# Third normalisation, projections and first bias banks as one pipeline by chunk, in a two-layer kernel on one core

**Profiler page.** How to read it: one execution, slowest core, us unless ns; L and a number is a source line. 1 busy time by engine, 2 the same in 40 slices (tenths; PEclk the granted TensorE clock), 3 DMA queues, 4 the chain that set the end, 5 groups by cost and what they waited for, 6 DMA issues and landing times.

```text
span 928.2 us, 22599 instructions
## 1 busy us (share of the span) xinstructions
PE 807.5 (87%) x8710; PEld 552.5 (60%) x8710; DVE 587.2 (63%) x1613; ACT 375.0 (40%) x730; POOL 268.7 (29%) x267
## 2 busy tenths in 40 slices
PE   5766989999958889999999999998999899999940
PEld 4543556666635446566566565655566688988940
DVE  8567676666788887786876877778557322222218
ACT  3592122222223205355254462655654344444423
POOL 2660000000264601010110201203776434444430
PEclk9887999999979957999999999999999999999975
DMA  5700141427123860141332413312231457777736
GB/s 159 293 1 1 39 161 40 159 101 242 41 105 112 239 190 18 47 117 31 99 71 70 105 29 98 67 32 57 61 91 50 156 154 217 222 218 220 223 116 216
DMA packets 107827, 108.37 MB, mean 117 GB/s; under 512 B 48892, under 2 KB 93644, under 8 KB 106796
## 3 DMA queue, kind: packets, MB, share of 16 engines
q1 hardware_dynamic: 103196, 97.82, 36.4%
q0 software_dynamic: 4544, 9.35, 2.9%
HBM read 82.15 MB, written 44.78 MB: 137 GB/s over the span
## 4 chain that ended last, share of the span: by engine, by line
PE 57%; DVE 19%; DMA 6%; issue 5%; ACT 5%; POOL 5%; SPq 2%; POOLq 0%; DVEq 0%
PE bank L1949 7%; PE bank L2169 6%; PE bank L2179 6%; PE bank L1783 5%; PE bank L1794 5%; PE bank L1795 5%; PE bank L1889 4%; DVE sb_arena L1379 4%; PE bank L1841 4%; DMA expert_results<-sb_arena 3%; PE bank L1867 3%; DVE sb_arena L1369 2%; PE bank L1921 2%; PE bank L2088 2%; DVE sb_arena L1371 2%
## 5 line engine op out<-in xcount | busy, mean ns | idle before, releaser
L1379 DVE TRANSPOSE_TENSOR_REDUCE sb_arena<-bank 128x16 f32<-128x512 f32 x192 | 120.3, 684 | 25.7 <-PE bank L1889 24.6
L938 ACT ACTIVATE sb_arena<-bank 128x512 f32<-128x512 f32 x192 | 99.2, 602 | 50.1 <-PE bank L1889 50.1
L1026 ACT ACTIVATE sb_arena<-bank,sb_arena 128x256 f32<-128x256 f32 x156 | 65.3, 471 | 95.2 <-PE bank L2169 94.4
L779 POOL DMA_INDIRECT expert_results<-sb_arena x78 | 74.8, 960 | 89.5 <-DVE sb_arena L1638 77.0
L895 ACT ACTIVATE sb_arena<-bank 128x512 f32<-128x512 f32 x64 | 38.1, 597 | 145.2 <-PE bank L1795 145.2
L1783 PEld LDWEIGHTS bank<-sb_arena 128*128 128x128 f32 x512 | 68.1, 196 | 42.7 <-issue 25.0
L1783 PE MATMUL bank<-sb_arena 128*128 128x128 f32 x512 | 70.6, 282 | 11.6 <-DVE sb_arena L1211 11.6
L2169 PE MATMUL bank<-sb_arena 128*128 128x256 f32 x312 | 77.5, 392 | 3.3 <-DVE sb_arena L1634 2.7
L2179 PE MATMUL bank<-sb_arena 128*128 128x128 f32 x624 | 75.9, 275 | 0.0
L1211 DVE TENSOR_TENSOR sb_arena<-sb_arena,bank 128x512 f32<-128x512 f32 x64 | 43.6, 684 | 50.6 <-ACT sb_arena L895 50.3
L1273 DVE SCALAR_TENSOR_TENSOR sb_arena<-bank,sb_arena 128x128 f32<-128x128 f32 x256 | 71.7, 343 | 2.2 <-PE bank L1783 2.2
(11 more groups left out here) (264 smaller groups left out, 1368.3 us busy)
## 6 DMA issues: line engine op xcount, KB each, us to landing
sb_arena<-in_w SPq DMA_DIRECT2D x39, 578.0 KB, 4.0
dispatched_rows<-in_padding SPq DMA_DIRECT2D x8, 2064.0 KB, 9.7
sb_arena<-dispatched_rows SPq DMA_DIRECT2D x39, 129.0 KB, 2.3
sb_arena<-q_parts SPq DMA_DIRECT2D x8, 512.0 KB, 5.8
sb_arena<-k_parts SPq DMA_DIRECT2D x8, 512.0 KB, 7.2
context_rel<-sb_arena SPq DMA_DIRECT2D x256, 8.0 KB
sb_arena<-expert_results SPq DMA_DIRECT2D x16, 256.0 KB, 6.0
q_parts<-sb_arena SPq DMA_DIRECT2D x24, 128.0 KB, 2.5
```

The source lines that it names most:

```text
L779: nc.gpsimd.indirect_dma_start(yD[:, :], bass.IndirectOffsetOnAxis(ap=rid[:, k, r:r + 1], axis=0), YS[:, k, r, :], None).then_inc(s_yo[k], 16)
L938: nc.scalar.activation(dst, src, ACT.Exp).then_inc(s_ex, 1)
L1379: v.tensor_reduce(dst.rearrange("p h b -> p (h b)"), bank[r % RING][:, :].rearrange("p (b c) -> p b c", c=32), AX, ALU.max, apply_transpos ...
```

**Starting point.**

- time, median of 3: 936.47 us
- profiled execution: own time: 930.02 us
- profiled execution: span: 928.2 us
- mean granted TensorE clock: 0.925
- TensorE busy: 807.5 us (87%)
- VectorE busy: 587.2 us (63%)
- ScalarE busy: 375.0 us (40%)
- GpSimd busy: 268.7 us (29%)
- DMA packets, bytes: 107827, 108.37 MB

**Reference program.**

```python
x = x + gb * _L0_ffn_ref(h, ...)                # layer 0 experts, 8 of them, computed densely
mod = (_silu(L1_c) @ L1_wmod).reshape(L1_c.shape[0], 6, 1, -1)
sa, ca, ga, sb, cb, gb = (mod[:, i] for i in range(6))
...
h = _layernorm(x, axis=-1) * (1 + ca) + sa      # the third normalisation
# _L1_attn_ref(h, ...): 16 heads of 8, rotary, relative positions, causal
q, k, v = shape(h @ w_q.T), shape(h @ w_k.T), shape(h @ w_v.T)
q = _apply_rotary_interleave(q, cos, sin) / sqrt(8)
k = _apply_rotary_interleave(k, cos, sin)
scores = einsum('bhqd,bhkd->bhqk', q, k) + einsum('bhqd,qkd->bhqk', q, rel)
attn = softmax(where(causal, scores, -1e18))
ctx = einsum('bhqk,bhkd->bhqd', attn, v) + einsum('bhqk,qkd->bhqd', attn, rel)
x = x + ga * (ctx @ w_o.T)
```

**Modification.** The weights and tables of the projections (Wqkv, ropes, rel0, relv) get a place of their own in SBUF and are loaded ahead of the experts' work; the load of the gates moves behind the stores of chunk 3. The square roots are taken for chunks 0 to 4 at once, and then for each chunk; ScalarE normalises instead of VectorE. The transposes go to banks 6 and 7, and run two chunks ahead of the projections. VectorE takes the last statistics behind the rotary work of chunk 0. Behind each of the projections of chunks 4 to 7 two of the first pair's bias banks are made. The stored tiles HI, LO and VT have three slots instead of two, and the value tile's ones are set by GpSimd at the start of the experts.

```diff
@@ memory, and early loads (SyncE)
+QS = 3
+QD = 7
-        HI = R.take(4 * CH, BF16).rearrange("p (s w n) -> p s w n", s=2, w=2)
+        HI = R.take(2 * QS * CH, BF16).rearrange("p (s w n) -> p s w n", s=QS, w=2)
...
+            for dst, src in ((Wqkv[:, :, :], A["wqkv"]), (ropes[:, :, :], A["ropes"]), (rel0[:, :], A["rel0"]),
+                             (relv[:, :], A["rel0r"])):
+                sp.dma_start(dst, src).then_inc(s_wp, 16)
@@ stores (SyncE)
-                sp.wait_ge(s_v, c + 1)
-                k = c % 2
+                k = c % QS
...
+                sp.wait_ge(s_v, c + 1)
                 sp.dma_start(vD[c * CH:(c + 1) * CH, :].rearrange("(t p) n -> p t n", p=P),
                              VT[:, k, :, :]).then_inc(s_qst[k], 16)
...
+                if c == 3:
+                    sp.wait_ge(s_r0, NC)
+                    sp.dma_start(GATE[:, :, :, :].rearrange("p g b f -> p (g b f)"),
+                                 gD[2:4].rearrange("g b f -> (g b f)").partition_broadcast(P)).then_inc(s_gld, 16)
@@ ScalarE
-            layer_norm(2)
-            for c in range(NC):
-                k = c % 2
-                if c >= 2:
-                    act.wait_ge(s_qst[k], 16 * 7 * (c // 2))
+            def third_deviations(lo, hi):
+                act.wait_ge(s_mv, 2 * NC + hi)
+                ts = slice(lo * TPC, hi * TPC)
+                nc.scalar.activation(SD[:, ts], MV[:, ts, 1], ACT.Sqrt, bias=epsc[:, :]).then_inc(s_sd, 1)
+
+            def normalise3rd(c):
+                act.wait_ge(s_nbm, 2 + NC + (1 if c < 5 else c - 3))
+                wait(act, s_tr, 2 * NC + c - 1)
+                for T in range(c * TPC, (c + 1) * TPC):
+                    ins = nc.scalar.activation(XN[:, c % 2, T % TPC, :], X[:, T, :], ACT.Identity,
+                                               scale=RSTD[:, T:T + 1], bias=NB[:, T:T + 1])
+                ins.then_inc(s_xn, 1)
+
+            def features3rd(c):
+                act.wait_ge(s_tr, 2 * NC + c + 1)
+                for x in range(2):
+                    b = 2 * c + x
+                    ins = nc.scalar.activation(hT[:, b * S:(b + 1) * S], third_bank(c)[:, x * S:(x + 1) * S],
+                                               ACT.Identity, scale=MOD[:, 1, 1, b:b + 1], bias=MOD[:, 1, 0, b:b + 1])
+                ins.then_inc(s_hT, 1)
+
+            def high_parts(c):
+                k = c % QS
+                if c >= QS:
+                    act.wait_ge(s_qst[k], 16 * QD * (c // QS))
                 for w, src in ((0, QR), (1, KR)):
                     act.wait_ge(s_rot, 5 * c + 5) if w else act.wait_ge(s_qr, c + 1)
-                    nc.scalar.copy(HI[:, k, w, :], src[:, k, :]).then_inc(s_hi, 1)
+                    nc.scalar.copy(HI[:, k, w, :], src[:, c % 2, :]).then_inc(s_hi, 1)
+
+            third_deviations(0, 5)
+            normalise3rd(0)
+            normalise3rd(1)
+            for c in range(NC):
+                if c < 3:
+                    third_deviations(c + 5, c + 6)
+                features3rd(c)
+                if c + 2 < NC:
+                    normalise3rd(c + 2)
+                if c:
+                    high_parts(c - 1)
+            high_parts(NC - 1)
@@ VectorE (rotated(c) is the body of the loop over chunks before, with slot c % QS)
+                        if last and j == 2 * NC - 1:
+                            third_scales(0, 5)
...
-                    statistics0(NC - 1)
+            def third_scales(lo, hi):
+
+                dve.wait_ge(s_sd, 2 * NC + (1 if hi == 5 else hi - 4))
+                ts = slice(lo * TPC, hi * TPC)
+                link(v.reciprocal(RSTD[:, ts], SD[:, ts]))
+                v.scalar_tensor_tensor(out=NB[:, ts], in0=MV[:, ts, 0], scalar=-1.0, in1=RSTD[:, ts],
+                                       op0=ALU.mult, op1=ALU.mult).then_inc(s_nbm, 1)
...
-            normalise(2)
-            dve.wait_ge(s_wp, 16 * 4)
-            link(v.memset(VT[:, :, :, :], 1.0))
...
-            bias_out(0, 0, range(BG))
+            dve.wait_ge(s_wp, 16 * 4)
+            dve.wait_ge(s_vt, 1)
+            for c in range(NC):
+                rotated(c)
+                if c == 0:
+                    statistics0(NC - 1)
+                if c < 3:
+                    third_scales(c + 5, c + 6)
+                if c >= 4:
+                    bias_out(0, 0, range(2 * c - 8, 2 * c - 6))
             pair_maxima(0, 0)
@@ TensorE
+            def third_transposes(c):
+                pe.wait_ge(s_xn, 2 * NC + c + 1)
+                if c < 2:
+                    pe.wait_ge(s_acc[0], E * NC - 1 + c)
+                else:
+                    pe.wait_ge(s_hT, 2 * NC + (c - 1 if c < 6 else c))
+                for t in range(TPC):
+                    ins = nc.tensor.transpose(third_bank(c)[:, t * P:(t + 1) * P], XN[:, c % 2, t, :], ident[:, :])
+                ins.then_inc(s_tr, 1)
...
-            for g in range(BG):
-                relative_scores(0, 0, g)
+            third_transposes(0)
+            third_transposes(1)
+            pe.wait_ge(s_wp, 16 * 4)
+            for c in range(NC):
+                queries_keys_values(c)
+                if c + 2 < NC:
+                    third_transposes(c + 2)
+                if c == 4:
+                    pe.wait_ge(s_tab, 16 * 8)
+                    pe.wait_ge(s_tb, 1)
+                if c >= 4:
+                    for g in range(2 * c - 8, 2 * c - 6):
+                        relative_scores(0, 0, g)
             pe.wait_ge(s_rot, 5 * NC)
             pe.wait_ge(s_v, NC)
             pair(0, 0, first=True)
```

More of the change, by code:

```diff
@@ L174, in build @@
         R = Region(dense_base)
[L175 to L178, removed]
         RT_1 = R.take(2 * CH).rearrange("p (s n) -> p s n", s=2)
         RT_2 = R.take(2 * CH).rearrange("p (s n) -> p s n", s=2)
-        QR = R.take(2 * CH).rearrange("p (s n) -> p s n", s=2)
-        KR = R.take(2 * CH).rearrange("p (s n) -> p s n", s=2)
-        HI = R.take(4 * CH, BF16).rearrange("p (s w n) -> p s w n", s=2, w=2)
-        LO = R.take(4 * CH, BF16).rearrange("p (s w n) -> p s w n", s=2, w=2)
-        VT = R.take(2 * TPC * H * VW).rearrange("p (s t n) -> p s t n", s=2, t=TPC)
-        before_attention = max(R.at, scan_end, moe0_end)
+        assert R.at <= scan_end
+        before_attention = max(scan_end, moe0_end)
         R = Region(0)
@@ L212, in build @@
         attn_end = R.at
+        R = Region(attn_end)
+        Wqkv = R.take(5 * D).rearrange("p (w n) -> p w n", w=5)
+        ropes = R.take(4 * S).rearrange("p (w t) -> p w t", w=4)
+        rel0 = R.take(1)
+        relv = R.take(HD)
+        QR = R.take(2 * CH).rearrange("p (s n) -> p s n", s=2)
+        KR = R.take(2 * CH).rearrange("p (s n) -> p s n", s=2)
+        HI = R.take(2 * QS * CH, BF16).rearrange("p (s w n) -> p s w n", s=QS, w=2)
+        LO = R.take(2 * QS * CH, BF16).rearrange("p (s w n) -> p s w n", s=QS, w=2)
+        VT = R.take(QS * TPC * H * VW).rearrange("p (s t n) -> p s t n", s=QS, t=TPC)
         R = Region(attn_end)
@@ L327, in build @@
         s_v = sem("s_v")
-        s_qst = [sem("s_qst0"), sem("s_qst1")]
+        s_qst = [sem(f"s_qst{k}") for k in range(QS)]
+        s_vt = sem("s_vt")
         s_r0 = sem("s_r0")
@@ L408, in norm_bank, with third_bank @@
             return bank[5 + c if c < 2 else c % 2 if c < 7 else 7]
+        def third_bank(c):
+            return bank[6 + c % 2 if c < 6 else 7]
         def hidden_bank(c):
@@ L481, in _ @@
                     padding(e)
[L483 to L488, removed]
             def load_pair(i, k):
@@ L498, in _ @@
                 sp.wait_ge(s_lo, 2 * (c + 1))
-                sp.wait_ge(s_v, c + 1)
-                k = c % 2
+                k = c % QS
+                cols = slice(c * CH, (c + 1) * CH)
                 for w, dst, parts in ((0, qD, (HI, HI, LO)), (1, kD, (HI, LO, HI))):
                     for r, src in enumerate(parts):
-                        sp.dma_start(dst[:, HD * r:HD * (r + 1), c * CH:(c + 1) * CH], src[:, k, w, :]
-                                     ).then_inc(s_qst[k], 16)
+                        sp.dma_start(dst[:, HD * r:HD * (r + 1), cols], src[:, k, w, :]).then_inc(s_qst[k], 16)
+                sp.wait_ge(s_v, c + 1)
                 sp.dma_start(vD[c * CH:(c + 1) * CH, :].rearrange("(t p) n -> p t n", p=P),
@@ L507, in _ @@
                 if c == 1:
-                    sp.wait_ge(s_qst[0], 16 * 7)
+                    sp.wait_ge(s_qst[0], 16 * QD)
                     sp.wait_ge(s_tab, 16 * 8)
                     load_pair(0, 0)
-            for k in range(2):
-                sp.wait_ge(s_qst[k], 16 * 7 * NC // 2)
+                if c == 3:
+                    sp.wait_ge(s_r0, NC)
+                    sp.dma_start(GATE[:, :, :, :].rearrange("p g b f -> p (g b f)"),
+                                 gD[2:4].rearrange("g b f -> (g b f)").partition_broadcast(P)).then_inc(s_gld, 16)
+            for k in range(QS):
```

(38 more changed lines are left out.)

**Estimate beforehand.** VectorE was taken to bound the kernel where the change acts, after a hole between two stages. The terms were 15 us for the stretch plus 1 for the clock, less 0.5 for slow matmuls: 921 us, range 914.5 to 928.5.

**Effect.** The kernel now needs 1.5% less time.

| | before | after |
|---|---|---|
| median of the timed runs | 936.4 us (929.5 to 936.57, 4 runs) | 918.21 us (916.28 to 920.17, 4 runs) |
| ratio | | 0.985, 95% interval 0.9818 to 0.9881 |
| profiled execution: own time, span | 930.02, 928.2 us | 918.26, 916.4 us |
| mean granted clock | 0.925 | 0.935 |
| VectorE busy, ScalarE busy | 587.2, 375.0 us | 576.4, 387.7 us |

The kernel is faster by 1.2 to 1.8%, 11 to 17 us, with 14 us in the middle. The two medians differ by 18.2 us and the two spans of the profiled executions by 11.8.

A forecast was written before the change was run, and what follows sets the result against it.

The forecast's parts named there:

- The hole between the stages: Last accumulation (267.9) to first projection read (285.26): TensorE waits 8.62 us; early start puts first rotary product at about 272.
- The end of the stretch: First maxima, after the bias banks: VectorE's work ends near 323 against 337.9, a gain of 15 us.
- The stores: Stores of projection chunks: third slot removes store waits (one was 3.13 us), though the 2 MB gate load runs among them.
- The clock: First round of maxima, clock 0.50 from 336 to 353.8: denser work may keep it up, worth 1 to 2, counted 1 us.
- The way it could have been slower: Shared queue for stores, gate and pair loads: 3 us lost per chunk over seven, about 941 us; slower had chance 0.03.
- The end: Behind the first pair: the order is the same, so the 16 us gain, less 0.5, should last to the end.

**Why the prediction was right, and which of its sizes were off.**

The prediction said 921 us, in a range of 914.5 to 928.5; the kernel took 918.21 us, against 936.4 before. The main cause is the early start of the projections: with the start alone put back (all statistics, then all normalising on VectorE, then the projections, with the transposes in banks 0 and 1 again) the kernel took 928.37 us, ratio 0.9958 to before, and the time from the last expert accumulation to the first maxima rose from 54.0 to 65.0 us, of the 70.3 that the kernel before took. But the start needs the other parts. With two slots and the bias banks behind all projections, as in the kernel before, the early start shortened that stretch by 5.6 us only, and the kernel took 926.52 us.

- **The hole between the stages** was read rightly. The prediction had VectorE and TensorE waiting there while all chunks were normalised. The first rotary product was forecast at 272 and came at 273.1, against 285.3 before. When the scales of the first five chunks had to wait for all statistics, it came at 280.5: early scales are worth 6.5 us of the stretch, and the rest of the start, with ScalarE normalising and no wait for the features of all chunks, 4.5.
- **The end of the stretch**, the first maxima, was forecast near 323 and came at 322.3, and that close only because errors cancel. The work began 1.1 us late. The first chunk took VectorE 6.8 us (273.08 to 279.88) where a later one mostly takes 4.0: 1.65 us are waits for TensorE's first projections, which ran at a granted clock of 0.50 to 0.59 and were counted as 0.5 us, and 0.9 is a slow key addition. Against that the other seven chunks took 28.2 us where 32.1 were counted at 4.6 each, because the chunk chosen for the sum held a key addition of 1.36 us. The bias banks took the 10.6 us that were counted, the last statistics and scales 2.4 instead of 2.8, and the one wait behind the first chunk 1.2 instead of 1. In the new order most of the key additions run beside less of GpSimd's work: the median of this operation fell from 1.12 to 0.75 us. The Trainium skill, in Advanced Engine Details and Errata, section GPSIMD Details, says that GpSimd shares a read and a write interface with VectorE, and that it conflicts with VectorE instructions that have two inputs in SBUF. By that rule this addition, whose inputs are both in SBUF, is slow only beside GpSimd, and the trace agrees: 1.65 us at 277.52, beside a GpSimd subtraction that began at 277.45, and 0.75 us at 305.01, which shared only its first 0.1 us with a GpSimd addition and ended before the next subtraction at 305.98. An addition that GpSimd joins late can stay at 0.75 us too, as at 288.49 in the kernel before, with a GpSimd subtraction from 288.82 on.
- **The stores.** "The third slot takes the store waits off" is what the changed kernel shows, 4.0 us of VectorE's waits before and none after, but the slot doesn't do it by itself. With three slots and the bias banks behind all projections VectorE waited 2.7 us for a store again. Taken away alone, the slot costs 3.4 us of the stretch and the spacing by bias banks 4.1, and both together 10.7. The likely reason, which the traces fit but no run isolates, is that an early start packs the same 8 MB of stores into less time, with the 2 MB gate load among them. The sum came out right as it priced the parts together: the losses of 11.0, 3.4 and 4.1 us, each from one part taken away alone, add up to 18.5, where the whole stretch gained 16.3.
- **The clock.** The step "a denser stage may keep it up" failed. The granted clock was 0.50 from 324 to 342 too, the 1.2 GHz level, after TensorE had waited 0.91 and 1.42 us at the first scores; in the kernel before it was 0.50 from 326 to 358. Counted from the first maxima, the full clock was back after some 22 us before and 21 us after, so almost nothing was won. The term of 1 us for it measured 0.6: the stretch from first to last maxima went from 277.3 to 276.7 us. That the term was small hid the miss.
- **The way it could have been slower**, stores losing 3 us per chunk, didn't come about. The changed kernel's VectorE waited for no store. The mechanism is real: with the early start but two slots and the bias banks behind, VectorE waited 6.6 us for stores in three waits.
- **The end.** The gain was expected to last. At the last maxima it is 16.1 us, and 15.9 at the first expert tile. The expert tiles themselves, from the first up matmul to the last down matmul, then took 154.4 us before and 158.2 after in the profiled executions, and 153.1 to 156.4 in the six kernels of the experiments, none of which changed anything there. So the spans' 11.8 us understate the gain of the changed stretch by 4 us, and the medians of four runs, 18.2 us apart, overstate it. The time of the kernel before spread from 928.97 to 938.01 us over the later series. Of the 4 us, 2.5 come with the clock: from the first up matmul to the first down matmul the eight profiled executions took 6.2 to 6.4 us in six cases, at a granted clock of 0.75 to 0.77, and 8.6 and 8.8 us in the other two, at 0.51 and 0.50; the changed kernel's is the longest. Why the clock came back later in those two was not tried.

What stays open: how much of the store waits of the early start alone is the gate load, which stands among the stores there and stood ahead of them before. No run put it back; the longest of these waits, 3.8 of the 6.6 us, ended at 302.32, before that load was issued at 303.10, so it is not the load's. An early start without the early weights was not tried either. In the kernel before, the projection weights were issued at 271.61 and took 7.5 us to land, so at about 279, while the changed kernel's projections begin at 270.89; a start as early as this needs the early weights too.

**What to carry to other kernels.**

When a barrier between two stages is taken away, look at once at the resource of the second stage that the hole had been giving time to; here it was the store queue, and without more slots and other work among the stores half of the gain is lost again (5.6 of 11.0 us). Price parts that share a stretch together, and read each part's worth with the others in place and with them absent. Compare kernels by a mark inside the trace, from the last common event to the first one behind the change: here it told parts of 3 to 4 us apart where whole times of one kernel spread by 4 to 9 us. Such a mark is one trace's, so look which part of it repeats from kernel to kernel (here 4.8 us in four of them).

**What the runs showed of the hardware that was not expected.**

The low clock outlasts the waits that came before it by far. In the changed kernel TensorE waited 0.91 and 1.42 us at the first scores, and the granted clock then stayed at 0.50 from 324 to 342, where TensorE was busy 16.75 of 18 us, mostly with score and bias matmuls of 32 rows or 32 columns. At the projections, with matmuls of 128 x 128, it went from 0.50 to 1.00 while TensorE was busy 3.33 and then 4.00 of 4 us. The first three of these windows (length, TensorE busy, clock, DMA share, GB/s) are the first transposes and projections, the fourth is the scores:

```profile
268.00:272.00 4.00, 3.33 (x10) 0.50 0.02 4
272.00:276.00 4.00, 4.00 (x7) 0.59 0.00 0
276.00:280.00 4.00, 4.00 (x19) 1.00 0.00 0
...
324.00:328.00 4.00, 4.00 (x46) 0.50 0.62 169
```

The Trainium skill, in TensorE: Matmul & The Clock Gate, section What's actually happening, has activity release the clock; the trace agrees at the projections. At the scores a busy TensorE was not enough for it: the clock stayed at 0.50. No run changed these matmuls, so what makes the difference stays open.
